# Two-layer transformer kernel on one core: the low-rank products of the last feed-forward part are added into its weights on the chip, and its loop is unrolled

**Trace summary.** The page is one execution under the profiler, slowest core; times in us unless marked ns, Lnnn a source line. Parts: engine busy times, 40 slices in busy tenths (PEclk is TensorE's granted clock), DMA queues, the critical chain, the costliest instruction groups (busy, mean ns, idle before and its releaser), DMA issues. The chain is left out here.

```text
span 1888.9 us, 34715 instructions
## 1 busy us (share of the span) xinstructions
PE 1762.9 (93%) x11225; PEld 1302.0 (69%) x11225; DVE 1209.3 (64%) x2244; ACT 720.0 (38%) x1534; POOL 715.2 (38%) x837
## 2 busy tenths in 40 slices
PE   4988999999978999999999999999999999899998
PEld 3643343333856887887878878878878878777776
DVE  7778888744476676676676676676576676533434
ACT  4424555567014514515515415425325325311111
POOL 3002422115055355354254265255364362323432
PEclk9988999999989999999999999999999999999999
DMA  5000000000020000001001001001001010011101
GB/s 135 1 1 2 2 1 2 2 2 12 1 71 23 18 18 24 18 17 29 12 17 35 7 17 35 6 18 40 1 19 39 12 36 19 15 50 33 39 24 45
DMA packets 30600, 42.39 MB, mean 22 GB/s; under 512 B 11397, under 2 KB 12549, under 8 KB 30453
## 3 DMA queue, kind: packets, MB, share of 16 engines
q1 hardware_dynamic: 30474, 40.55, 7.8%
HBM read 38.25 MB, written 2.10 MB: 21 GB/s over the span
## 5 line engine op out<-in xcount | busy, mean ns | idle before, releaser
L1454 DVE TENSOR_TENSOR ptnl<-ps,ptnh 128x512 fp32r<-128x512 f32 (+1 forms) x320 | 204.0, 638 | 135.3 <-ACT ptnh L1372 129.8
L1372 ACT ACTIVATE ptnh<-ps 128x512 fp32r<-128x512 f32 (+1 forms) x320 | 177.6, 555 | 268.3 <-PE ps L1298 265.3
L68 PE MATMUL ps<-xth,wh 128*128 128x512 f32 (+1 forms) x560 | 223.6, 399 | 1.6 <-DVE xtl L148 1.6
L668 ACT ACTIVATE pt<-ps 128x512 f32<-128x512 f32 x288 | 171.8, 597 | 137.8 <-PE ps L483 86.3
L70 PE MATMUL ps<-xth,wl 128*128 128x512 f32 (+1 forms) x560 | 221.3, 395 | 0.0
L69 PE MATMUL ps<-xtl,wh 128*128 128x512 f32 (+1 forms) x560 | 221.3, 395 | 0.0
L976 POOL TENSOR_TENSOR wl<-wl,onehot 128x256 f32 (+1 forms) x128 | 93.9, 734 | 327.8 <-DVE onehot L800 318.1
L816 DVE TENSOR_REDUCE negm<-ps 128x128 f32 (+14 forms) x256 | 184.5, 754 | 45.0 <-PE ps L461 40.7
L1442 DVE TENSOR_REDUCE negm<-ps 128x1 f32<-128x768 f32 (+3 forms) x224 | 183.6, 820 | 36.5 <-PE ps L1276 33.8
L68 PE MATMUL ps<-ptnh,vh 128*128 128x256 f32 x576 | 183.7, 319 | 10.2 <-DVE ptnl L1454 9.7
L70 PE MATMUL ps<-ptnh,vl 128*128 128x256 f32 x576 | 161.3, 280 | 0.0
(11 more groups left out here) (221 smaller groups left out, 3982.2 us busy)
## 6 DMA issues: line engine op xcount, KB each, us to landing
raw<-in_w SPq DMA_DIRECT2D x48, 256.0 KB, 2.6
raw<-in_wo SPq DMA_DIRECT2D x32, 256.0 KB, 2.6
raw<-in_gate_main SPq DMA_DIRECT2D x10, 256.0 KB, 2.8
raw<-in_up_main SPq DMA_DIRECT2D x10, 256.0 KB, 2.7
raw<-in_down_main SPq DMA_DIRECT2D x10, 256.0 KB, 2.8
resid<-in_x SPq DMA_DIRECT2D x4, 512.0 KB, 5.2
out<-resid SPq DMA_DIRECT2D x8, 256.0 KB, 2.0
wl<-in_wq SPq DMA_DIRECT2D x1, 1024.0 KB, 8.1
```

Of the source, the lines that this page charges most:

```text
L68: pe.matmul(out, lh, rh, start=first, stop=False)
L668: nc.scalar.activation(pt[:, at, :], ps[:, TB[at], :], ACT.Exp).then_inc(exp_done, 1)
L1372: nc.scalar.activation(ptnh[:, i % PT_RING, 0:w], ps[:, b, 0:w], ACT.Copy).then_inc(high_ready, 1)
L1454: nc.vector.tensor_tensor(ptnl[:, i % PT_RING, 0:w], ps[:, b, 0:w], ptnh[:, i % PT_RING, 0:w].bitcast(F32), ALU.subtract).then_inc(low_rea ...
```

**Timings so far.**

- runs: 1891.42, 1885.12, 1886.32 us; median 1886.32
- profiled execution: span 1888.9 us from its first to its last instruction; the page gives no other time for it
- granted TensorE clock, mean: 0.976 of full speed
- PE busy over the span: 93%
- `gated`: 1640.4 us to the end, 248.5 us
- one tile of `gated`: 20.10 us (first `resid` sum of tile 0 at 1687.65 us, of tile 1 at 1707.75 us)

**Reference program.**

```python
def _matmul_lora(x, w, a, b, scale=1.0):
    out = jnp.einsum('bsd,hd->bsh', x, w)
    out = out + jnp.einsum('bsr,hr->bsh', jnp.einsum('bsd,rd->bsr', x, a), b) * scale
    return out
gate = _matmul_lora(x, gate_w, gate_a, gate_b)
up = _matmul_lora(x, up_w, up_a, up_b)
hidden = jax.nn.silu(gate) * up
out = _matmul_lora(hidden, down_w, down_a, down_b)
```

**Modification.** Instead of applying the low-rank factors to the activations, the kernel forms B A for each weight tile on PE and adds it to the raw tile before the tile is split.

- `arep` is `a` replicated three times; ACT (gate and up) and POOL (down) make it, at the start of `gated`. PE turns it (`turn_a`, 19 transposes in 5 groups), ACT copies the result into `sta` and DVE subtracts to make its low band.
- `stb` (columns of `b` for tiles 0 and 1) and `stc` (the rest, and `down_b`) are split in the same way. The raw columns for tiles 0 and 1 are loaded during `layer1` into `rot`, a buffer that `layer1` has used for its rotations (`rota`, `rotb`, `vt`, now kept outside the block). POOL clears it with a memset ahead of the last group, and SP has six more DMAs there.
- `fold(j, which)` makes B A: for gate and up 4 matmuls of 96 rows x 128 columns each, for down one of 512 columns, into banks 6 and 7 in turn. DVE adds the bank to `raw` (line 1824 of the changed kernel). ACT now makes the high part of the weights (line 1765 there), POOL the low part (line 1875 there).
- PE's queue per tile is `gate_up(j+1)`, `fold(j+2, 0)`, `fold(j+2, 1)`, `down(j)`, `fold(j+2, 2)`. The front has `turn_a` and folds before and inside `gate_up(0)`.
- `xa`, `bnow`, `anow`, `hidden_a`, `ha` and their matmuls are gone, and so is the hardware loop.

Before, the split of `a`, the memset of `braw` and the split of `b` stood there, and the weights did not pass through DVE. The core of the diff:

```diff
+            def clear_low_rank():
+                pool.wait_ge(rotated_ready, KV1 * 10)
+                pool.wait_ge(kq_ready, KV1 * 10)
+                nc.gpsimd.memset(keep["rot"][0:RROWS, 0:2 * BEGIN], 0.0).then_inc(low_rank_zero, 1)
...
+            def fold(j, which):
+                f = 3 * j + which
+                if f >= 2:
+                    pe.wait_ge(fold_added, f - 1)
+                out, n = fold_bank(j, which), rows(j)
+                if which < 2:
...
+                    for c in range(DT):
+                        last = pe.matmul(out[:, c * n:(c + 1) * n], sta[:, which * D + c * P:which * D + (c + 1) * P], b, start=True, stop=True)
+                else:
...
+                    last = pe.matmul(out, sta[:, 2 * D + j * P:2 * D + j * P + n], stc[:, DB_COLS], start=True, stop=True)
+                last.then_inc(fold_filled, 1)
...
-                        if isinstance(j, int) and j == 0:
-                            pe.wait_ge(xa_ready, 4)
-                        pe.wait_ge(now_ready, 2 * j + 2)
-                        last = pe.matmul(out, bnow[:, par, which, 0:n], xa[:, which, b * BLK:(b + 1) * BLK], start=False, stop=True)
...
+            gate_up(0, (first_folds, more_turns))
+            for j, which in ((0, 2), (1, 0), (1, 1)):
+                fold(j, which)
+            turn_a(4)
+            fold(1, 2)
+            for j in range(FT):
+                if j + 1 < FT:
+                    gate_up(j + 1)
+                if j + 2 < FT:
+                    fold(j + 2, 0)
+                    fold(j + 2, 1)
+                down(j)
+                if j + 2 < FT:
+                    fold(j + 2, 2)
...
+            def add(j, which):
+                f = 3 * j + which
+                dve.wait_ge(fold_filled, f + 1)
+                if j >= 2:
+                    dve.wait_ge(raw_in[3 * (j % 2) + which], 16 * (j // 2))
+                nc.vector.tensor_tensor(tile(raw, j, which), fold_bank(j, which), tile(raw, j, which), ALU.add).then_inc(fold_added, 1)
...
+                if j + 2 < FT:
+                    add(j + 2, 0)
+                    add(j + 2, 1)
                 dve.wait_ge(added, ST * j + 1)
                 for t in range(ST):
                     dve.wait_ge(down_filled, ST * j + (t + 2))
                     nc.vector.tensor_tensor(resid[:, t, :], ps[:, 4 + t % 2, :], resid[:, t, :], ALU.add).then_inc(added, 1)
-            walk(dve, lambda: hidden(0), body)
+                if j + 2 < FT:
+                    add(j + 2, 2)
```

More of the change, by code:

```diff
@@ L50 @@
 RS, RROWS = 32, 96
+BEGIN = 2 * P
 class Count:
@@ L1633, in _ @@
+            for j in range(2, FT):
+                for which in range(3):
+                    sp.wait_ge(w_split, 3 * j + (which - 5))
+                    load_chunk(sp, a, raw, j, j % 2, which, rows(j), raw_in[3 * (j % 2) + which])
             for t in range(ST):
@@ L1640, in _, with turn_a @@
             pe.sem_inc(down_filled, 1)
-            pe.wait_ge(a_low, 1)
-            for g in range(2):
-                for b in range(NB):
[L1645 to L1653, removed]
+            def turn_a(i):
+                bank, c0, c1 = A_TILES[i]
+                pe.wait_ge(*((gu_spread, 1) if i < 2 else (down_spread, 1)))
+                if i >= 2:
+                    pe.wait_ge(a_low, i - 1)
+                for c in range(c0, c1):
+                    last = nc.tensor.transpose(ps[0:RROWS, bank, (c - c0) * P:(c - c0 + 1) * P],
+                                               arep[:, c, :], identf[:])
+                last.then_inc(a_turned, 1)
@@ L1669, in gate_up, with down @@
                     last.then_inc(gu_filled, 1)
-            def hidden_a(j, par):
-                n = rows(j)
+            def down(j):
+                n, par = rows(j), j % 2
+                if j == 0:
+                    pe.wait_ge(a_low, len(A_TILES))
                 pe.wait_ge(hid_low, 2 * j + 2)
[L1674 to L1682, removed]
@@ L1684, in down @@
[L1684 to L1685 removed]
                 pe.wait_ge(w_split, 3 * j + 3)
[L1687 to L1689 removed]
                 for t in range(ST):
[L1691 removed]
+                    if not (j == 0 and t < 2):
                         pe.wait_ge(added, ST * j + max(1, t))
[L1693 to L1712, removed]
+                    products(pe, ps[:, 4 + t % 2, :], (hidh[0:n, par, t * P:(t + 1) * P], hidl[0:n, par, t * P:(t + 1) * P]),
+                             (wh[0:n, 3 * par + 2, :], wl[0:n, 3 * par + 2, :]), True, True).then_inc(down_filled, 1)
@@ L1714, in _ @@
         @block.scalar
         def _(act):
[L1716 to L1726, removed]
-                                     ACT.Copy).then_inc(now_ready, 1)
-                tile = slice(2 * DT + j, 2 * DT + j + 1) if isinstance(j, int) else bass.ds(2 * DT + j, 1)
-                nc.scalar.activation(anow[:, par, :, :].unsqueeze(2), asplit[:, :, tile, :].bitcast(F32), ACT.Copy).then_inc(now_ready, 1)
```

265 lines of the change are left out of this document (155 added, 110 removed).

**Predicted.** PE bounds `gate_up`, and the loop PE, DVE, bank bounds `down`. Gains of 0.7 (tiles 0 to 8), 1.7 (tile 9), 3.3 (tile 10) and 4.5 (front) make 10.2 us, giving 1876.1 us, range 1868.0 to 1882.0.

**Outcome.** New time over old: 0.9921, so faster.

| | before | after |
|---|---|---|
| runs beside each other, median | 1888.86 us (1885.12 to 1891.42) | 1873.16 us (1872.08 to 1874.25) |
| ratio, 95% interval | | 0.9921 [0.9902, 0.9940] |
| profiled span | 1888.9 us | 1872.5 us |
| start of `gated` to the end of the last `resid` sum | 1640.40 to 1886.43: 246.0 us | 1636.39 to 1870.00: 233.6 us |
| step from tile to tile | 20.12 us | 19.74 us |

The forecast was 1876.1 with a range of 1868 to 1882. The ratio means 14.9 us less, against 10.2 forecast, and its interval leaves out 1: the changed kernel is faster by 0.6 to 1.0%. I cut the two traces at the same events: `gated`'s first instruction, T0 of tile 0, T0 of tile 9 (T0 is the end of `gate_up`, as in the prediction), the last sum.

The account below looks back on a forecast made before the run.

Parts of the forecast that it names:

- What bounds the tile: In tiles 0 to 8, PE bounds `gate_up`; in `down`, DVE's first `resid` sum delays all that follows; a tile takes 20.02.
- Rival A: Whole kernel: PE's work decides, nine tiles gain 10.9 instead of 0.7, total 1865.9 us; chance 0.10.
- PE's wait ahead of block 2: In `down`, PE's pause before block 2 grows to 1.35 us in one piece, against 0.25 before.
- The size of the tiles' term: Tiles 0 to 8: a gain of 0.08 us a tile, 0.7 for nine, with fold sums at 0.695 each.
- Tiles 9 and 10: The last two tiles: tile 9 gains 1.7 us, tile 10 gains 3.3; 4.1 from T0(9) to the last sum.
- The front: From `gated`'s start to `gate_up(1)`: serial chains replace the `xa` matmuls and a stall, gaining 4.5 us, bounds 0.5 to 6.3.
- Both clock falls: In the front, PE's clock is low as `gate_up(0)` and `gate_up(1)` begin, each fall charged at 1.8 us.
- the second chain: In the front, from `gate_up(0)`'s end at 1662.25, folds, sums and POOL's remainders before `gate_up(1)` take 4.5 us, to 1666.75.
- Short matmuls at the low clock: In the front's first folds, four short matmuls take 1.12 us, 0.28 each, not the skill's 0.11 each.
- Rival D: In the tiles, short fp32r matmuls cost 0.4 us or more each, making block 0 late: 1887 us, no change; chance 0.05.
- Rivals B and C: B: the front gives nothing, 1880.6 us, chance 0.16. C: the clock falls in every `down`, 1888 to 1896, chance 0.06.
- layer1: In the attention block, POOL's added memset and SP's six DMAs cost 0, bounds 0 and 0.5 us slower.

Follow-up runs that it names:

- no_hidden_a: The kernel before without the six matmuls of `hidden_a` in tiles 0 to 9, DVE's work unchanged: 1880.51 us, ratio 0.9957.
- ahead_and_warm: The changed kernel with gate and up folds one tile further ahead and unused matmuls in PE's pauses of the front: 1863.29 us, ratio 0.9873.
- no_fold_sums: The changed kernel without DVE's two sums of gate and up folds for tiles 2 to 10, PE's folds kept: 1867.83 us, ratio 0.9900.
- folds_mid: The changed kernel with gate and up folds and their sums moved between the halves of `gate_up`: 1870.40 us, ratio 0.9909.
- folds_ahead: The changed kernel with gate and up folds one tile further ahead, in PE's pauses of `down`, sums behind the eighth `resid` sum: 1866.20 us, ratio 0.9889.
- the repeat: The changed kernel measured once more, nothing altered, against the kernel before: 1874.99 us, ratio 0.9937.
- the six kernels here: The kernel before, the changed kernel, and four variants with `hidden_a` or fold sums left out or folds moved; steps from 18.66 to 20.12 us.
- warm_front: The changed kernel with 18 unused matmuls around the first folds and nine ahead of `gate_up(1)`: 1874.07 us, ratio 0.9918.

**Why the prediction was nearly right.**

- **What bounds the tile: right.** The chain T0, `hid`, two sums, first `resid` sum decides, and PE's relief turned into a longer wait. Rival A would have needed a step of 18.9; it is 19.74, and no_hidden_a gives back 0.85 of 1.40. PE's wait ahead of block 2, reckoned by steps as in the prediction, is 1.13 (1697.31 + 1.39 to 1699.83) instead of 1.35, because the first `resid` sum came 0.27 earlier.
- **The size of the tiles' term: wrong, and the step that failed.** I priced a fold sum at 0.695, half of the "1.39 for two" in the earlier trace rows. But that pair held a wait: the second sum of a pair waits for PE to fill its bank. In an unbroken row DVE starts one such instruction every 0.60, three times in a row after 1697.29. With 0.60 instead of 0.695 for three starts the first sum is at T0 + 2.64, a tile at 19.74: nine tiles give 9 x 0.38 = 3.4, and the last of them, with folds of 96 columns, 0.3 more, 3.7 instead of 0.7. The rows had it: 1686.19 and 0.69 is the duration of one, not its distance to the next.
- **Tiles 9 and 10: right**, 4.1 of 4.1, with some luck in it: tile 9's first sum gave 0.93 (forecast 0.77), the way from it to tile 10's first sum 2.24 (2.1), the rest of tile 10 0.93 (1.2).
- **The front: right in kind, 0.8 too good.** Both clock falls came. `gate_up(0)` started 0.75 late (DVE's start at the barrier; the forecast's own terms add up to 1648.3, not 1648.4), the second chain took 4.54 as forecast (1659.52 to 1664.06), the second fall cost 1.4 instead of 1.8. From `gate_up(0)` to `gate_up(1)` it is 18.92 with the first fall and 16.71 in ahead_and_warm without one, so that fall cost 2.2 and not 1.8; in no_fold_sums, folds_mid and folds_ahead the same stretch took 19.24, 17.99 and 19.45, 1.3 to 2.7. The low clock ended 13.7 us after the block's start in the changed kernel, at 14.4, 11.7 and 14.9 in those three: the further it reached into `gate_up(0)`, the more it cost.
- **Short matmuls at the low clock**: eight took 1.97 (1641.23), 0.25 each, near the 0.28 of the earlier trace rows. The Trainium skill, "TensorE: Matmul & The Clock Gate", section "Back-to-back issue gap", calls the formula behind the 0.11 the gap of an isolated matmul; eight at 0.11 would take 0.9, and these, each with 96 x 128 weights of its own, took 1.97. At full clock eight put `down` 0.85 behind T0 (1696.46 to 1697.31), as assumed. Rival D is out.
- **Rivals B and C are out.** The front gave 4.6, of which 0.9 are the four matmuls less in `gate_up(1)`. The clock did not fall in the tiles (1.00 from 1676 to 1870), though PE stood idle there for up to 0.94 at a time in the rows shown.
- **`layer1`: right**, ratio 0.9999.
- **The rest of the gap** to the first measurement, 14.9 against 10.2: the block gives 12.4 (4.6, 3.7 and 4.1), so 2.2 is the sum's error. The 2.2 would be 3.0 but for the front's error the other way. The other 2.5 is very likely not the change's: in the repeat the ratio gives 11.9, the block's 12.4 (a ratio of 0.9934) lies within both intervals, and the block's start varies from one execution to the next.

**What to carry to other kernels.**

Where two engines pass a buffer back and forth, look for a step made of the busy engine's work up to the hand-off, the time to the other engine's first instruction, and a fixed rest, as in the six kernels here; taking work from an engine pays only until the other one is late. Put added work where its engine waits: the same folds made a tile 1.08 us longer in one place than in another (19.74 and 18.66). Read what an instruction costs in a row from the distance between starts without a wait in between, not from a summed duration. And compare the granted clock of two profiles, stretch by stretch, before a difference between them is put down to a change: in the front here one fall cost up to 2.7 us, and it came or stayed away behind the same instructions.

**What was not expected of the hardware.**

- A duration of 0.69 and a distance of 0.60: DVE's sums of 128 x 512 with one PSUM operand overlap their neighbours by 0.09 us.
- PE paused 1.25 us ahead of `gate_up(0)` in warm_front and 1.28 in ahead_and_warm, after the same instructions, and the clock fell in the one and not in the other. Ahead of `gate_up(1)` it paused 2.14 in folds_mid and 2.13 in the changed kernel, again after the same instructions; it fell in the latter only. The length of the pause alone doesn't settle it; what does stays open.
- DVE's cast of 96 x 512 took 0.36 alone and 1.52 beside POOL's subtraction, which took 2.71 for two instead of the 2.56 that it takes in the tiles. In the six kernels where this cast started 0.02 to 0.03 behind POOL's first subtraction it took 1.52 to 1.54; in warm_front and ahead_and_warm, where it started 0.23 ahead of it, 0.41. All of it was off the path: the first of the two, for which `gate_up(0)` waits, kept its 1.27. Rows of the changed kernel:

```profile
1639.39 0.36 DVE L1806 CAST stb<-rot 96x512 fp32r<-96x512 f32 x1
1643.82 2.71 POOL L1875 TENSOR_TENSOR wl<-raw,wh 128x512 fp32r<-128x512 f32 x2 [6.37 <-ACT wh L1765]
1643.85 1.52 DVE L1837 CAST stc<-lraw 96x512 fp32r<-96x512 f32 x1
```
